# A decoder layer with a mixture of experts on one core: the last token tile's shared expert computed beside the plan, and GpSimd's residual sum placed between row scatters and list scatters

## The chip, the core and the metric

The kernel runs on one core of a Trainium2 chip. The core has five engines that run their own instruction streams and meet only at semaphores: TensorE (PE), VectorE (DVE), ScalarE (ACT), GpSimd (POOL) and SyncE (SP), which here only issues DMAs. The metric is the device time of one execution in microseconds, as the median over runs. TensorE's clock has two levels, 1.2 and 2.4 GHz; the profile's granted clock tells them as 0.50 and 1.00.

## The reference, cut to what matters

4096 tokens (64 sequences of 64) of width 256 pass through self attention, cross attention over a context, and this feed-forward block, each with a residual sum:

```python
h = _rmsnorm(hidden_states, norm_w)            # hidden_states: layernorm of x
x = h.reshape(-1, Hd)
routed = _moe_core(x, gate_w, w13, w2)         # 32 experts, top 4 of each token
shared = jax.nn.silu(x @ shared_gate_w) * (x @ shared_up_w) @ shared_down_w
out = residual + (routed + shared).reshape(B, S, Hd)
```

In `_moe_core` each token takes the four experts of highest gate score, and each expert has a buffer of 1024 rows, filled in the order of tokens. `shared` is the shared expert, which every token passes.

## The kernel before

The work has three stages. The first handles 32 token tiles of 128 tokens in a software pipeline of 37 steps. In step n each engine does, in an order written out by hand, one part of several tiles: A0, A1, A2 (self attention and norms of tiles n, n-1, n-2), T1, T2 (cross attention of tiles n-3, n-4) and C (feed-forward head of tile n-5). Step 36 has only part C of the last tile, 31; steps 34 and 35 have only a few parts, so little is left there to lie beside part C. Each `st.wait(name, lag)` waits until the semaphore `name` counts the tile at that lag.

Part C of a tile runs like this. DVE adds the last projection to the residual row (L943), takes statistics, makes the normed `y` (L959) and the row of hidden values `hrow` (L972). PE transposes it (L504) into `hT`. Then come the shared expert's gate and up products on PE (L574, 8 matmul records, bank TB) and the router logits (L509 with `w_gate`, same bank). ACT computes a sigmoid in three passes, `eg`, `gs`, `eg` (L817 to L821). DVE takes the top values of the logits (L1031), `gs` (L1033), the indices (L1035), `dl` (L1036), `act_s` (L1038), `topf` (L1040), the one-hot `oh` (L1042) and `mask_h` (L1048). PE multiplies `act_s` by the down weights (L636) and then counts earlier tokens of each expert (L641, L642). DVE forms `pk` (L1062), adds the shared expert's output to the residual (L1064), updates `seen` (L1067), and after some small operations on four columns writes `slot` (L1101), the row numbers at which the tile's four copies are to be stored.

GpSimd's part of a step is, in this order: add `y` to the tile's residual row (L1283, semaphore `res_ok`, for which DVE's `pk` waits), add a bias to the row of tile n-2 (L1286), wait for `slot`, then issue four indirect DMAs that scatter the tile's hidden rows to `expert_rows` (L1268, row scatters) and four that scatter the tokens' numbers to `token_lists` (L1275, list scatters). So the sum for tile t+1 stands behind all eight scatters of tile t.

The second stage is the plan, between pipeline and experts. PE sums the experts' counts from `seen` (L663), PE and DVE build a table of the row tiles (L665 to L675), and DVE writes `eid` (L1130), the number of the expert of each row tile. SP waits for `eid` and for all row scatters (L436), loads the first four row tiles (L440), waits for all list scatters (L445) and loads the lists (L446). DVE meanwhile waits for a small table, `spare`, which GpSimd writes after its last scatter (L1296), and does four small operations with it (L1132 to L1138).

The third stage has 160 row tiles: transpose (L504 into TA or TB by turns), expert products (L708, L719) on PE, SiLU on ACT, copies and products on DVE, and a scatter of each result by GpSimd (L1314). A last loop over the 32 token tiles gathers four results for each token and adds them to the residual.

Of the kernel before, what the change touches and what calls it, by code (L numbers as in the profile page):

```python
# [28 lines left out]
P = 128  # L29
L = 64  # L30
D = 256
# [14 lines left out]
def decoder_layer_kernel(nc, a, out):  # L46
# [24 lines left out]
    with ExitStack() as ctx:  # L71
# [410 lines left out]
        def _(pe):  # L482
# [28 lines left out]

            def scores(st, first, last):
# [30 lines left out]
            def step(st):  # L543
# [133 lines left out]

            def list_sums():
# [48 lines left out]
        def _(act):  # L727
# [39 lines left out]

            def step(st):
# [45 lines left out]
                if st.on(C):  # L814

                    st.wait("gu_ps", C)
                    A_(eg[:], TB[:, 0:P], ACT.Exp, scale=-1.0).then_inc(s["eg_ok"], 1)  # L817
                    st.wait("eg_ok", C)
                    A_(gs[:], eg[:], ACT.Ln, bias=ones[:, 0:1]).then_inc(s["lne_ok"], 1)
                    st.wait("lne_ok", C)  # L820
                    A_(eg[:], gs[:], ACT.Exp, scale=-1.0).then_inc(s["sig_ok"], 1)  # L821
# [31 lines left out]


# [26 lines left out]
        def _(v):  # L881
# [56 lines left out]
            def step(st):  # L938
# [89 lines left out]
                if st.on(C):  # L1028

                    st.wait("eg_ok", C)  # L1030
                    nc.vector.max(top[:], TB[:, D:D + E]).then_inc(s["top_ok"], 1)  # L1031
                    st.wait("sig_ok", C)
                    tt(gs[:], TB[:, 0:P], eg[:], ALU.mult).then_inc(s["gs_ok"], 1)  # L1033
# [3 lines left out]
                    st.wait("gs_ok", C)  # L1037
                    tt(act_s[:], TB[:, P:2 * P], gs[:], ALU.mult).then_inc(s["act_ok"], 1)  # L1038
# [17 lines left out]
                if st.on(C):  # L1056
                    st.wait("ew_ok", C)
                    nc.vector.reciprocal(rs[:], es[:]).then_inc(s["rs_ok"], 1)
                    st.wait("dn_ps", C)
                    st.wait("res_ok", C)  # L1060
# [3 lines left out]
                    tt(row(st, C), row(st, C), TB[:, 0:D], ALU.add).then_inc(s["acc_ok"], 1)  # L1064
# [65 lines left out]
            nc.vector.tensor_copy(eid[:, 0:MT], S[0:2, 1, 0:MT]).then_inc(s["eid_ok"], 1)  # L1130
            v.wait_ge(s["spare_ok"], 1)
# [8 lines left out]
            link()  # L1140
            def step2(st):
# [248 lines left out]
```

## Time and profile before

| what | value |
| --- | --- |
| runs of the kernel before | 1020.46, 1020.39, 1015.22 us; median 1020.39 us |
| the profiled execution's own time | 1020.43 us |
| its span in the profile | 1018.6 us |
| mean granted TensorE clock | 0.921 |
| busy: PE, DVE, ACT, POOL | 863.3, 734.9, 500.2, 459.1 us |

The span runs from the first to the last instruction, and 1.8 us of the execution's own time lie around it. The first stage goes from the start to about 676 us, the plan to about 690 us, the row tiles to about 945 us, and the last loop to the end. A busy time is the sum of an engine's instruction records and says nothing of who waits for whom; for that there are the chain of waits and the timeline. The number behind `x` in a row is the count of instructions, and the brackets say how long the engine was idle before and what released it.

### The profile page before, as it was taken

To read this page: it belongs to the slowest core of one execution; us is meant where nothing else is said; L and a number is where in the kernel's file an instruction comes from. 1 tells how busy PE (TensorE), PEld (TensorE's weight loads), DVE (VectorE), ACT (ScalarE), POOL (GpSimd) and SP (SyncE) were. 2 spreads that over 40 slices of the span, in tenths; PEclk is the share of its full clock that TensorE was granted. 3 is DMA by queue.
4 is the path that set the end of the run, shared out by engine and by line. 5 is a ranking of instruction groups with operands and counts; after the bars stand their busy time and mean duration, and the time that the engine had idled before them with its cause. 6 is when DMAs were issued, how large, how long until landed. Compare 5 with 4: busy or idle time off the path is not lost.

```text
span 1018.6 us, 39309 instructions
## 1 busy us (share of the span) xinstructions
PE 863.3 (85%) x14715; PEld 728.5 (72%) x14715; DVE 734.9 (72%) x2231; ACT 500.2 (49%) x1478; POOL 459.1 (45%) x516
## 2 busy tenths in 40 slices
PE   2888988999999999999999997749999999999000
PEld 2666777777878788787787875538999999899000
DVE  3245877888888888888888887636666666565698
ACT  2444544555655656556565653214555555555000
POOL 4000334554545536455354554664666666566100
PEclk9888999999999999999999999558999999999555
DMA  9999664111111111111111122415555555554797
GB/s 316 427 422 416 199 153 153 49 35 31 47 35 44 39 30 50 35 44 38 31 50 34 44 66 64 126 44 143 172 171 168 172 172 172 159 170 151 259 319 267
DMA packets 82629, 140.50 MB, mean 138 GB/s; under 512 B 14097, under 2 KB 66961, under 8 KB 80401
## 3 DMA queue, kind: packets, MB, share of 16 engines
q1 hardware_dynamic: 59984, 65.55, 21.8%
q0 software_dynamic: 17920, 37.84, 10.9%
q10 hardware_dynamic: 4544, 34.64, 8.2%
q8 instruction: 121, 1.98, 1.0%
q14 instruction: 60, 0.48, 0.2%
HBM read 62.29 MB, written 75.69 MB: 135 GB/s over the span
## 4 chain that ended last, share of the span: by engine, by line
PE 65%; issue 12%; POOL 8%; DVE 8%; DMA 3%; ACT 2%; ACTq 1%; DVEq 0%; SPq 0%; another core or an unknown queue 0%; POOLq 0%
PE TA L509 9%; PE S L509 8%; POOL results L1314 6%; PE QQ L529 5%; PE QQ L538 5%; PE KK L538 5%; PE KK L518 4%; PE S L592 3%; PE QQ L708 3%; PE KK L708 3%; PE TB L574 3%; PE S L719 3%; DVE w L1209 3%; PE S L625 2%; PE QQ L504 2%
## 5 line engine op out<-in xcount | busy, mean ns | idle before, releaser
L1268 POOL DMA_INDIRECT expert_rows<-hrow,slot x128 | 124.0, 969 | 246.1 <-DVE slot L1101 205.9
L1314 POOL DMA_INDIRECT results<-v_s,rows_u x160 | 153.4, 959 | 104.4 <-issue 84.2
L1275 POOL DMA_INDIRECT token_lists<-tid,slot x128 | 125.5, 981 | 39.0 <-issue 39.0
L719 PE MATMUL S<-w,ao 128*128 x320 | 96.4, 383 | 0.3 <-DVE ao L1164 0.3
L708 PE MATMUL QQ<-kblk,pr_t 128*128 128x128 f32 x640 | 85.5, 277 | 1.3 <-DVE kblk L1159 1.3
L708 PE MATMUL KK<-kblk,v_t 128*128 128x128 f32 x640 | 84.9, 276 | 0.0
L708 PEld LDWEIGHTS QQ<-kblk,pr_t 128*128 128x128 f32 x640 | 78.6, 194 | 1.6 <-DVE kblk L1159 1.6
L708 PEld LDWEIGHTS KK<-kblk,v_t 128*128 128x128 f32 x640 | 78.2, 193 | 0.2
L529 PE MATMUL QQ<-pr_t,v_s 32*32 32x32 f32 x4096 | 61.1, 198 | 19.7 <-issue 10.5
L750 ACT COPY pr_t<-w 128x512 f32 x80 | 49.5, 618 | 54.8 <-issue 42.4
L529 PEld LDWEIGHTS QQ<-pr_t,v_s 32*32 32x32 f32 x4096 | 49.1, 109 | 35.8 <-issue 17.5
L518 PEld LDWEIGHTS KK<-w 32*32 32x32 f32 x4096 | 43.0, 106 | 41.9 <-issue 41.6
L750 ACT COPY v_t<-w 128x512 f32 x80 | 49.5, 619 | 41.4 <-issue 41.3
L1170 DVE COPY v_s<-S 128x256 f32<-128x256 f32 x160 | 66.5, 416 | 4.3 <-DMA results<-v_s,rows_u 3.7
L509 PE MATMUL TA<-w,c_t 128*128 128x512 f32 x128 | 68.0, 657 | 0.4 <-issue 0.4
L538 PEld LDWEIGHTS QQ<-xT,w 128*128 128x128 f32 x512 | 65.0, 199 | 2.6 <-ACT xT L750 0.8
L538 PE MATMUL QQ<-xT,w 128*128 128x128 f32 x512 | 65.2, 283 | 0.5 <-ACT xT L750 0.5
L538 PE MATMUL KK<-xT,w 128*128 128x128 f32 x512 | 62.7, 275 | 1.6 <-issue 1.2
L1286 POOL TENSOR_TENSOR resid<-resid,b_x 128x256 f32<-128x256 f32 x32 | 23.4, 732 | 84.8 <-ACT x1n L763 84.8
L538 PEld LDWEIGHTS KK<-xT,w 128*128 128x128 f32 x512 | 59.9, 192 | 1.9 <-issue 1.9
L1164 DVE TENSOR_TENSOR ao<-QQ,ao 128x128 f32<-128x128 f32 x80 | 23.3, 292 | 46.9 <-ACT ao L867 46.8
L1164 DVE TENSOR_TENSOR ao<-KK,ao 128x128 f32<-128x128 f32 x80 | 23.3, 292 | 46.5 <-ACT ao L867 46.4
(221 smaller groups left out, 2087.8 us busy)
## 6 DMA issues: line engine op xcount, KB each, us to landing
expert_rows<-resid ACTq DMA_DIRECT2D x16, 2048.0 KB, 32.7
soft<-expert_rows SPq DMA_DIRECT2D x160, 128.0 KB
w<-results SPq DMA_DIRECT2D x32, 512.0 KB, 4.7
w<-in_w SPq DMA_DIRECT2D x5, 2048.0 KB
c_t<-in_ctxT SPq DMA_DIRECT2D x32, 128.0 KB
out<-soft SPq DMA_DIRECT2D x32, 128.0 KB, 3.5
results<-v_s,rows_u POOLq DMA_INDIRECT x160
expert_rows<-hrow,slot POOLq DMA_INDIRECT x128
```

Of the source, the lines that this page charges most:

```text
L509: last = mm(bank, lhs[:, k, :], w[:, k], start=(k == 0 and not biased), stop=(k == KC - 1))
L518: done = mm(KK[r, c * PADW:(c + 1) * PADW], q_t[r, c].rearrange("p h t -> p (h t)"), k_t[r, c].rearrange("p h t -> p (h t)"), start=True, ...
L529: done = mm(QQ[r, c * PADW:(c + 1) * PADW], v_s[r, st.par(T2), c, :], pr_t[r, c, :], start=True, stop=True)
L538: last = mm(bank[:, (f * KC + c) * P:(f * KC + c + 1) * P], w_f[:, n + f, k, c * P:(c + 1) * P], xT[:, k, :], start=(k == 0), stop=(k == K ...
L708: last = mm(bank[:, half * P:(half + 1) * P], stage[st.par(1)][:, k, half * FF:(half + 1) * FF], xgT[:, st.par(1), k, :], start=(k == 0), ...
L719: mm(S[:, st.par(2, 4), 0:D], ag[:, st.par(2), :], w2[:, bass.ds(e, 1), :].rearrange("p o d -> p (o d)"), start=True, stop=True).then_inc( ...
L750: nc.scalar.copy(dst_, src).then_inc(s[done], 1)
L1164: tt(ag[:, st.par(1), :], (QQ, KK)[st.par(1)][:, FF:2 * FF], sg[:, st.par(1), :], ALU.mult).then_inc(s["ag_ok"], 1)
L1170: nc.vector.tensor_copy(eo[:, st.par(2, 4), :], S[:, st.par(2, 4), 0:D]).then_inc(s["eo_ok"], 1)
L1268: gp.indirect_dma_start(out=expert_rows_d, out_offset=bass.IndirectOffsetOnAxis(ap=slot[:, st.par(C), k:k + 1], axis=0), in_=hrow[:, st.pa ...
L1275: gp.indirect_dma_start(out=list_d, out_offset=bass.IndirectOffsetOnAxis(ap=slot[:, st.par(C), k:k + 1], axis=0), in_=tid[:, st.par(C), k: ...
L1314: gp.indirect_dma_start(out=results_d, out_offset=bass.IndirectOffsetOnAxis(ap=rows_u[:, st.tile(SCATTER):st.tile(SCATTER) + 1], axis=0), ...
```

## The change

It has two parts.

The first concerns only the last token tile. In step 36 PE no longer computes the shared expert's gate and up products, nor its down product; ACT leaves out the sigmoid, and DVE leaves out `gs`, `act_s` and the sum to the residual. DVE's maximum now waits for the logits themselves (`gu_ps`) and no longer for ACT's first pass, and `pk` of that tile waits neither for the down product nor for GpSimd's sum (`res_ok`). The left-out work comes later: PE's gate and up products after the table's products, the down product after them, ACT's sigmoid after the pipeline, DVE's two products after `eid`, and the sum to the residual after the four operations with `spare`. Ahead of the second row tile's transpose, which uses the bank TB, PE waits for that sum (`acc_ok`).

The second concerns every token tile. GpSimd's list scatters of a tile move from the end of its step into the next step, behind the sum for the next tile (`res_ok`) and ahead of the bias sum. After the pipeline the lists of tile 31 follow.

```diff
@@ TensorE
+            def shared():
+                for f in range(2):
+                    for k in range(KC):
+                        last = mm(TB[:, f * P:(f + 1) * P], w_sgu[:, k, f, :], hT[:, k, :],
+                                  start=(k == 0), stop=(k == KC - 1))
+                return last
...
                 if st.on(C):
                     st.wait("hT_ok", C)
-                    for f in range(2):
-                        for k in range(KC):
-                            mm(TB[:, f * P:(f + 1) * P], w_sgu[:, k, f, :], hT[:, k, :],
-                               start=(k == 0), stop=(k == KC - 1))
+                    if st.n < STEPS - 1:
+                        shared()
...
                 if st.on(C):
-                    st.wait("act_ok", C)
                     st.wait("topi_ok", C)
-                    mm(TB[:, 0:D], act_s[:], w_sd[:], start=True, stop=True).then_inc(s["dn_ps"], 1)
+                    if st.n < STEPS - 1:
+                        st.wait("act_ok", C)
+                        mm(TB[:, 0:D], act_s[:], w_sd[:], start=True, stop=True).then_inc(s["dn_ps"], 1)
...
             last.then_inc(s["table_ps"], 1)
 
+            pe.wait_ge(s["pk_ok"], NT)
+            shared().then_inc(s["gu_ps"], 1)
+            pe.wait_ge(s["act_ok"], NT)
+            mm(TB[:, 0:D], act_s[:], w_sd[:], start=True, stop=True).then_inc(s["dn_ps"], 1)
+
...
                     pe.wait_ge(g_in[st.par(0, 4)], st.dma(0, 4))
+                    if st.n == 1:
+                        pe.wait_ge(s["acc_ok"], NT)
...
@@ ScalarE
             pipeline(act, step)
 
+            act.wait_ge(s["gu_ps"], NT + 1)
+            sigmoid(NT)
...
@@ VectorE
-                    st.wait("eg_ok", C)
+                    if st.n < STEPS - 1:
+                        st.wait("eg_ok", C)
+                    else:
+                        st.wait("gu_ps", C)
                     nc.vector.max(top[:], TB[:, D:D + E]).then_inc(s["top_ok"], 1)
...
-                    st.wait("dn_ps", C)
-                    st.wait("res_ok", C)
+                    if st.n < STEPS - 1:
+                        st.wait("dn_ps", C)
+                        st.wait("res_ok", C)
                     st.wait("pos_ps", C)
...
             nc.vector.tensor_copy(eid[:, 0:MT], S[0:2, 1, 0:MT]).then_inc(s["eid_ok"], 1)
+            v.wait_ge(s["sig_ok"], NT)
+            tt(gs[:], TB[:, 0:P], eg[:], ALU.mult).then_inc(s["gs_ok"], 1)
+            v.wait_ge(s["gs_ok"], NT)
+            tt(act_s[:], TB[:, P:2 * P], gs[:], ALU.mult).then_inc(s["act_ok"], 1)
             v.wait_ge(s["spare_ok"], 1)
...
             link()
+            v.wait_ge(s["dn_ps"], NT)
+            v.wait_ge(s["res_ok"], NT)
+            tt(resid[:, NT - 1, :], resid[:, NT - 1, :], TB[:, 0:D], ALU.add).then_inc(s["acc_ok"], 1)
+
             def step2(st):
...
@@ GpSimd
                     st.wait("y_ok", C)
                     tt(row(st, C), row(st, C), y[:], ALU.add).then_inc(s["res_ok"], 1)
+                if st.on(C + 1):
+                    enter(st, C + 1, range(TOPK))
                 if st.on(A2):
                     st.wait("x1n_ok", A2)
                     tt(row(st, A2), row(st, A2), b_x[:, 3, :], ALU.add).then_inc(s["bo_ok"], 1)
...
                     enter_rows(st, range(TOPK))
-                    enter(st, range(TOPK))
 
             pipeline(g, step)
+            enter(Step(g, STEPS // 2, STEPS % 2), C + 1, range(TOPK))
```

The line numbers of the changed file are higher than those of the kernel before: L1268 becomes L1300, L1275 becomes L1307, L1283 becomes L1315, L1286 becomes L1320, L1296 becomes L1330.

Three places show what moved. First GpSimd, the end of the pipeline, from the bias sum of step 33 on. Before:

```order
L1286 TENSOR_TENSOR resid<-resid,b_x 128x256
L1268 DMA expert_rows<-hrow,slot 49152x256 x4
L1275 DMA token_lists<-tid,slot 49152x1 x4
L1283 TENSOR_TENSOR resid<-resid,y 128x256
L1268 DMA expert_rows<-hrow,slot 49152x256 x4
L1275 DMA token_lists<-tid,slot 49152x1 x4
L1283 TENSOR_TENSOR resid<-resid,y 128x256
L1268 DMA expert_rows<-hrow,slot 49152x256 x4
L1275 DMA token_lists<-tid,slot 49152x1 x4
L1283 TENSOR_TENSOR resid<-resid,y 128x256
L1268 DMA expert_rows<-hrow,slot 49152x256 x4
L1275 DMA token_lists<-tid,slot 49152x1 x4
```

After:

```order
L1320 TENSOR_TENSOR resid<-resid,b_x 128x256
L1300 DMA expert_rows<-hrow,slot 49152x256 x4
L1315 TENSOR_TENSOR resid<-resid,y 128x256
L1307 DMA token_lists<-tid,slot 49152x1 x4
L1300 DMA expert_rows<-hrow,slot 49152x256 x4
L1315 TENSOR_TENSOR resid<-resid,y 128x256
L1307 DMA token_lists<-tid,slot 49152x1 x4
L1300 DMA expert_rows<-hrow,slot 49152x256 x4
L1315 TENSOR_TENSOR resid<-resid,y 128x256
L1307 DMA token_lists<-tid,slot 49152x1 x4
L1300 DMA expert_rows<-hrow,slot 49152x256 x4
L1307 DMA token_lists<-tid,slot 49152x1 x4
```

Each sum with `y` now stands between the row scatters and the list scatters of the tile before it, and the row scatters of tile 31 follow the list scatters of tile 30 with no sum between.

Second PE, from the last tile's transpose to the first two row tiles (`soft` is the buffer of the loaded rows). Before:

```order
L504 MATMUL TB<-ident,hrow 128x128 x2
L574 MATMUL TB<-hT,w_sgu 128x128 x4
L509 MATMUL TB<-w_gate,hT 128x32 x2
L636 MATMUL TB<-w_sd,act_s 128x256
L641 MATMUL TB<-mask_h,before 128x32
L642 MATMUL TB<-seen,ones_h 128x32
L663 MATMUL TA<-ones_h,seen 32x1
```

After, with the end of the plan:

```order
L504 MATMUL TB<-ident,hrow 128x128 x2
L509 MATMUL TB<-w_gate,hT 128x32 x2
L647 MATMUL TB<-mask_h,before 128x32
L648 MATMUL TB<-seen,ones_h 128x32
L669 MATMUL TA<-ones_h,seen 32x1
...
L679 MATMUL S<-c_t,ecol 2x160 x2
L681 MATMUL S<-c_t,ones 128x160 x2
L515 MATMUL TB<-hT,w_sgu 128x128 x4
L687 MATMUL TB<-w_sd,act_s 128x256
L504 MATMUL TA<-ident,soft 128x128 x2
```

The gate and up products and the down product went from in front of the count to behind the table.

Third DVE, the end of the plan after the change (before, the rows with `gs`, `act_s` and `resid` were not there):

```order
L1154 CAST eid<-S 2x160
L1156 TENSOR_TENSOR gs<-TB,eg 128x128
L1158 TENSOR_TENSOR act_s<-TB,gs 128x128
L1160 TENSOR_SCALAR b_x<-S 128x160
L1161 TENSOR_SCALAR last_j<-jcol 128x2
L1163 TENSOR_TENSOR b_x<-b_x 128x160
L1166 TENSOR_SCALAR past<-expert_row,ecol,last_j 128x32 x2
L1171 TENSOR_TENSOR resid<-resid,TB 128x256
L1191 COPY kblk<-TA 128x256
L1191 COPY kblk<-TB 128x256
```

The sum to the residual stands behind the operations with `spare` and ahead of the first row tile's copy.

## Rows read from the trace of the kernel before

**Rows 1.** The page: the chain that ended last, by engine.
```profile
PE 65%; issue 12%; POOL 8%; DVE 8%; DMA 3%; ACT 2%; ACTq 1%; DVEq 0%; SPq 0%; another core or an unknown queue 0%; POOLq 0%
```

**Rows 2.** Timeline of one full step; columns: start us, us, engine, line, operation.
```profile
354.84 0.80 DVE L1036 TENSOR_SCALAR dl<-top 128x4 f32<-128x4 f32 x1
354.86 0.73 POOL L1286 TENSOR_TENSOR resid<-resid,b_x 128x256 f32<-128x256 f32 x1
...
355.94 0.29 DVE L1042 TENSOR_TENSOR oh<-expert_row,topf 128x128 f32<-128x128 f32 x1
...
356.26 0.38 DVE L1048 TENSOR_REDUCE mask_h<-oh 128x32 bf16<-128x128 f32 x1
...
357.07 0.18 PE L641 MATMUL TB<-mask_h,before 128*128 128x32 bf16 x1
```

**Rows 3.** Waits over the whole span: us in total, times, longest us.
```profile
POOL expert_rows L1268 <- DVE slot L1101: 205.9, 31, 9.6
```

**Rows 4.** Timeline of step 34 (tile 29), 643 to 647 us.
```profile
643.94 0.96 POOL L1275 DMA_INDIRECT token_lists<-tid,slot  x1 [0.30 <-issue]
...
644.26 0.79 DVE L1040 CAST topf<-topi 128x4 f32<-128x4 uint32 x1
...
644.93 0.73 POOL L1283 TENSOR_TENSOR resid<-resid,y 128x256 f32<-128x256 f32 x1
...
646.28 0.21 PE L641 MATMUL TB<-mask_h,before 128*128 128x32 bf16 x1 [1.20 <-DVE mask_h L1048]
```

**Rows 5.** Lines L1040 and L1042, 640 to 662 us: ns min/median/max, first and last start.
```profile
L1040 DVE CAST topf<-topi x2: 756/773/790, 644.3 to 659.7; 128x4 f32<-128x4 uint32 x2
L1042 DVE TENSOR_TENSOR oh<-expert_row,topf x2: 739/740/740, 645.1 to 660.5; 128x128 f32<-128x128 f32 x2
```

**Rows 6.** Line L1283, whole span: who waited for it (us, times).
```profile
  DVE pk L1062: 2.7, 2
```

**Rows 7.** Timeline from the last tile to the row tiles, 662 to 691 us.
```profile
664.52 0.98 POOL L1268 DMA_INDIRECT expert_rows<-hrow,slot  x1 [3.49 <-DVE slot L1101]
...
668.04 2.07 PE L574 MATMUL TB<-hT,w_sgu 128*128 128x128 f32 x8 [0.46 <-ACT hT L750]
...
668.48 0.96 POOL L1268 DMA_INDIRECT expert_rows<-hrow,slot  x1 [0.30 <-issue]
...
672.26 0.96 POOL L1275 DMA_INDIRECT token_lists<-tid,slot  x1 [0.31 <-issue]
...
672.63 0.16 DVE L1040 CAST topf<-topi 128x4 f32<-128x4 uint32 x1
...
675.34 0.29 DVE L1062 TENSOR_TENSOR pk<-oh,TB 128x128 f32<-128x128 f32 x1 [1.74 <-POOL resid L1283]
...
681.65 0.96 POOL L1268 DMA_INDIRECT expert_rows<-hrow,slot  x1 [0.30 <-issue]
...
684.08 0.31 DVE L1130 CAST eid<-S 2x160 int32<-2x160 f32 x1 [2.69 <-PE S L675]
...
687.68 0.28 POOL L1296 IOTA b_x<- 128x160 f32 x1
...
688.72 0.51 DVE L1138 TENSOR_SCALAR past<-expert_row,ecol,last_j 128x32 f32<-128x32 f32 x2
...
690.13 0.69 PE L504 MATMUL TB<-ident,soft 128*128 128x128 f32 x2 [0.55 <-DMA soft<-expert_rows]
...
690.83 0.38 SPq L446 DMA_DIRECT2D c_t<-token_lists  x1
```

**Rows 8.** Waits of SP's queue, 600 to 700 us: us in total, times, longest.
```profile
SPq L436 <- DMA expert_rows<-hrow,slot: 36.1, 1, 36.1
...
SPq L445 <- DMA token_lists<-tid,slot: 1.2, 1, 1.2
...
SPq L439 <- DVE eid L1130: 0.3, 1, 0.3
```

**Rows 9.** Window 646 to 693 us: busy us of each engine, PEclk, DMA share, GB/s.
```profile
646.00:693.00 47.00, 26.47 (x275) 19.69 (x276) 21.42 (x96) 9.03 (x26) 24.98 (x27) 0.50 0.34 93
```

More of the change, by code:

```diff
@@ L766, in tiles, with sigmoid @@
                 return bank.rearrange("p (k t) -> p k t", t=P)
+            def sigmoid(number_):
+                A_(eg[:], TB[:, 0:P], ACT.Exp, scale=-1.0).then_inc(s["eg_ok"], 1)
+                act.wait_ge(s["eg_ok"], number_)
+                A_(gs[:], eg[:], ACT.Ln, bias=ones[:, 0:1]).then_inc(s["lne_ok"], 1)
+                act.wait_ge(s["lne_ok"], number_)
+                A_(eg[:], gs[:], ACT.Exp, scale=-1.0).then_inc(s["sig_ok"], 1)
             def step(st):
@@ L813, in step @@
                     normal(xn, row(st, A0), mv_a, r_a, st, "a", A0)
-                if st.on(C):
+                if st.on(C) and st.n < STEPS - 1:
                     st.wait("gu_ps", C)
-                    A_(eg[:], TB[:, 0:P], ACT.Exp, scale=-1.0).then_inc(s["eg_ok"], 1)
-                    st.wait("eg_ok", C)
-                    A_(gs[:], eg[:], ACT.Ln, bias=ones[:, 0:1]).then_inc(s["lne_ok"], 1)
-                    st.wait("lne_ok", C)
-                    A_(eg[:], gs[:], ACT.Exp, scale=-1.0).then_inc(s["sig_ok"], 1)
+                    sigmoid(st.tile(C) + 1)
                 if st.on(A2):
@@ L1028, in step @@
                 if st.on(C):
-                    st.wait("eg_ok", C)
+                    if st.n < STEPS - 1:
+                        st.wait("eg_ok", C)
+                    else:
+                        st.wait("gu_ps", C)
                     nc.vector.max(top[:], TB[:, D:D + E]).then_inc(s["top_ok"], 1)
-                    st.wait("sig_ok", C)
-                    tt(gs[:], TB[:, 0:P], eg[:], ALU.mult).then_inc(s["gs_ok"], 1)
+                    if st.n < STEPS - 1:
+                        st.wait("sig_ok", C)
+                        tt(gs[:], TB[:, 0:P], eg[:], ALU.mult).then_inc(s["gs_ok"], 1)
                     st.wait("top_ok", C)
@@ L1036, in step @@
                     ts(dl[:], top[:, 0:TOPK], top[:, 0:1], None, ALU.subtract).then_inc(s["dl_ok"], 1)
-                    st.wait("gs_ok", C)
-                    tt(act_s[:], TB[:, P:2 * P], gs[:], ALU.mult).then_inc(s["act_ok"], 1)
+                    if st.n < STEPS - 1:
+                        st.wait("gs_ok", C)
+                        tt(act_s[:], TB[:, P:2 * P], gs[:], ALU.mult).then_inc(s["act_ok"], 1)
                     st.wait("topi_ok", C)
@@ L1063, in step @@
                        ).then_inc(s["pk_ok"], 1)
-                    tt(row(st, C), row(st, C), TB[:, 0:D], ALU.add).then_inc(s["acc_ok"], 1)
+                    if st.n < STEPS - 1:
+                        tt(row(st, C), row(st, C), TB[:, 0:D], ALU.add).then_inc(s["acc_ok"], 1)
                     st.wait("pk_ok", C)
@@ L1130, in _ @@
             nc.vector.tensor_copy(eid[:, 0:MT], S[0:2, 1, 0:MT]).then_inc(s["eid_ok"], 1)
+            v.wait_ge(s["sig_ok"], NT)
+            tt(gs[:], TB[:, 0:P], eg[:], ALU.mult).then_inc(s["gs_ok"], 1)
+            v.wait_ge(s["gs_ok"], NT)
+            tt(act_s[:], TB[:, P:2 * P], gs[:], ALU.mult).then_inc(s["act_ok"], 1)
             v.wait_ge(s["spare_ok"], 1)
@@ L1270, in enter_rows, with enter @@
                         in_=hrow[:, st.par(C), :], in_offset=None).then_inc(h_sent[st.par(C)], 16)
-            def enter(st, ks):
+            def enter(st, lag, ks):
                 for k in ks:
                     gp.indirect_dma_start(
-                        out=list_d, out_offset=bass.IndirectOffsetOnAxis(ap=slot[:, st.par(C), k:k + 1], axis=0),
-                        in_=tid[:, st.par(C), k:k + 1], in_offset=None).then_inc(sent[st.par(C)], 16)
+                        out=list_d, out_offset=bass.IndirectOffsetOnAxis(ap=slot[:, st.par(lag), k:k + 1], axis=0),
+                        in_=tid[:, st.par(lag), k:k + 1], in_offset=None).then_inc(sent[st.par(lag)], 16)
             def step(st):
@@ L1287, in step @@
                 if st.on(C):
-                    if st.fixed and st.n == C:
+                    if st.n == C:
                         g.wait_ge(z_in, 16 * FILLS)
```

1 line of the change is left out of this document (added).

## The prediction

> **What bounds the kernel now.** I read four views, from coarse to fine. The chain that ended last puts 65% of the span on PE and 8% each on POOL and DVE [rows 1]. So what the change does off PE counts only where PE itself waits. The list of waits shows where that can't be: in 31 steps POOL stands idle for the tile's slots, 205.9 us in all or 6.6 us a step [rows 3]. In a full step POOL thus has time to spare, and its order should matter little. The line of POOL's sum with `y` says that DVE's `pk` waited for it only twice, 2.7 us together [rows 6]. One of the two is the last tile, 1.74 us [rows 7]; the other, 2.7 - 1.74 = 0.96 us, lies in step 33. So I looked closely at the steps in which the pipeline drains, and at the plan.
>
> There the reader is to see three things. In step 34, DVE's cast `topf` takes 0.79 us. It ends at 645.05, while POOL's last list scatter ends at 644.90; right behind it stands POOL's sum [rows 4]. The one-hot `oh` that follows takes 0.74 us. Both are as long in step 35 [rows 5]. Where no sum of POOL is near, `topf` takes 0.16 us [rows 7] and `oh` 0.29 us [rows 2]. PE waits 1.20 us for `mask_h`, which comes out of them [rows 4], so this stretch is on the path. Second, the last tile's `pk` waits for a POOL sum that stands behind four list scatters [rows 7]. Third, SP starts to load rows when two things are there: the last row scatter, whose wait ends first, and 0.3 us later `eid` [rows 8], done at 684.08 + 0.31 = 684.39 [rows 7]. The scatter's record ends at 681.65 + 0.96 = 682.61, its data were there at about 684.39 - 0.3 = 684.09, so it lands some 1.5 us after its record. The two paths are almost equally long, and a gain needs both shorter.
>
> **The change, part by part.** The sum is made against the profiled execution, 1020.43 us, which is the median of the three runs (1020.39) to 0.04 us.
>
> *Full steps (tiles 0 to 27).* POOL issues the same ten instructions. The sum with `y` comes some 5 us earlier, the lists 0.74 us later, and the bias sum again behind all eight scatters. What can change is where the bias sum falls on DVE. Today both sums lie side by side, and `dl` is stretched to 0.80 us until the bias sum ends at 355.59 [rows 2]. Between a sum and a scatter the gap isn't shown, since today a scatter after a sum always waits for slots. A scatter behind a scatter has a gap of 0.30 us; the first one after `slot` starts some 0.8 us after it. With 0.3 the bias sum ends at about the same time. Each 0.1 us more moves `dl`, `oh` and `mask_h` by as much. `mask_h` ends at 356.64 and PE needs it at 357.07 [rows 2], so 0.4 us of slack cover this. I take zero. If that cover were gone, each of some 27 steps would pay the excess (a rival below).
>
> *Step 33 (tile 28).* `pk` comes up to 0.96 us earlier. But the next DVE operations wait for PE's scores, and the bias sum now falls on the small sum `seen`, with both operands in SBUF like `oh`. Bounds: 0.5 us gained, 0.3 us lost; I take 0.
>
> *Steps 34 and 35 (tiles 29, 30).* POOL's sum moves ahead of the four list scatters, by 4 x 1.26 = 5 us, to where DVE waits for PE. Saved: for tile 29 (0.79 - 0.16) + (0.74 - 0.29) = 1.08 us, for tile 30 (0.76 - 0.16) + (0.74 - 0.29) = 1.05 us [rows 2, 5, 7]. PE waits for it, so both count: **2.1 us**. Bounds: 0.9 us, if only `oh` is freed, and 2.1 us.
>
> Here the list scatters will lie on `topf` and `oh`. The row that bears on it is the last tile's: `topf` at 672.63 runs in 0.16 us inside a list scatter that lasts from 672.26 to 673.22 [rows 7]. So scatters alone don't hold it. The Trainium skill, "SBUF — State Buffer", section on the two separate sides, says that the port pair DVE shares with GpSimd is an exclusive lock, held for the whole instruction, and that a cast of the two-port kind or an operation with two SBUF inputs is fully blocked behind a GpSimd operation. The trace agrees for sums (0.74 instead of 0.29 us); applied to a scatter's whole record it would leave tiles 29 and 30 their long `topf`, which is a rival below.
>
> *The last tile and the plan, path of `eid`.* The removed products took 2.07 us [rows 7] of PE ahead of the logits. DVE's start drops ACT's first pass, and `gs` and `act_s`, some 0.5 us, and `pk` no longer waits 1.74 us. Together 4.3 us. POOL's sum may now fall on this tile's `topf` and `oh`, and take back up to 1.1 us. So `eid` is ready at 680.1 to 681.2 instead of 684.4.
>
> *The same, path of the scatters.* POOL now decides. Its four row scatters of tile 30 run from 664.52 to 668.48 + 0.96 = 669.44 [rows 7]. Then the sum, 0.74 us, and eight scatters of 1.26 us: 669.44 + 0.74 + 10.1 = 680.3. The slots of tile 31 are there well before its turn. Landing 1.5 us later gives 681.8, against 684.4 today: 2.6 us. From this I take off 0.4 us for the gap after the sum: **2.2 us**. Bounds: 0.5 us and 2.7 us. The lower end comes from the lists: the last list scatter's record ends before 687.68, and SP's wait for it ends 3.1 us later, at 690.8 [rows 7, 8]. If tile 31's rows, now right behind tile 30's lists, land as late, 1.7 us of the gain are lost.
>
> *The moved work.* PE's gate and up products (2.07 us at this clock), ACT's three passes, DVE's two products and the down product (together some 5.5 us) begin behind the table at about 680.3 and end near 686. PE stands idle there until the first rows arrive, so it costs nothing. The new wait at the second row tile: DVE's sum is queued behind `spare`, which POOL writes after its last scatter. Today the operations with it end at 688.72 + 0.51 = 689.23; with the sum, 0.42 us, that is 689.65, and PE starts the transpose at 690.13 [rows 7]. POOL's last scatter, `spare` and the rows all move by the same 2.2 us, so 0.5 us of cover stay. What would be late next is that sum. Behind PE's wait stand all later row tiles, so a miss would count in full; I price it at 0 to 0.5 us and take 0.
>
> *Row tiles and last loop.* Nothing in them changed, and lists, `spare` and rows all come earlier together, so the gain is carried to the end. TensorE's granted clock is at 0.50, the 1.2 GHz level, from 646 to 693 us [rows 9]; it rose about 3 us after the row tiles' work had begun. A rise that comes later against the work costs half of the delay: 0 to 1.5 us, and as much can be won in the drain. I take none.
>
> **Sum:** 0 + 0 + 2.1 + 2.2 = 4.3 us, so 1020.43 - 4.3 = 1016.1, rounded **1016 us**, 0.4% less.
>
> **The rivals.**
> *A. The full steps pay (slower).* The bias sum now comes behind a sum, four scatters and their gaps. If the gap after the sum is 0.8 us, as after a wait, and the lists are stretched once more, `dl` ends 0.7 us later, 0.3 us past PE's slack of 0.4. That is 27 x 0.3 = 8 us lost, less 4.3: 1024 us. It decides from a delay of 0.4 us on; break-even is 0.56 us. For it: `dl` already is stretched by the sums [rows 2]. Against it: the gap between scatters is 0.30 us, and nothing in POOL's work grew.
> *B. Only part comes through.* Tile 31's rows land late behind the lists (-1.7), or list scatters hold `topf` (0.63 + 0.60 = 1.2 less). By the skill's lock, read for a scatter's whole record, it is the latter. Gain 2.6 to 3.1, with both 1.4: 1017 to 1019 us, middle 1018. Against it: `topf` at 672.63.
> *C. More comes through.* PE's shorter waits keep its clock at the 2.4 GHz level for another stretch of the drain, or step 33 gains too. Products of steps 34 and 35 would run at half their time. Price 2 to 4 us more: 1012 to 1014 us. For it: PE's wait of 1.20 us ends at 646.28 [rows 4], and the clock is down from 646 on [rows 9]. Against it: PE stays idle for longer than it works there.
>
> **How the numbers follow.** Forecast 0.62, A 0.07, B 0.20, C 0.11. The forecast's own bounds, terms added, are 0.9 + 0.5 = 1.4 us and 0.5 + 2.1 + 2.7 = 5.3 us of gain; 1.5 us of clock on each side make it 1014 to 1018 in the likely part. The three runs shown differ by 5 us, so a median can lie 1 or 2 us aside. The range, 1012 to 1019 us, leaves out A and the ends of C. A difference of 0.5%, 5.1 us, is about what a measurement of this kernel can tell from none. More than that is gained in C and in about a third of the forecast by clock and run scatter: 0.11 + 0.22 = 0.33. Slower by as much needs A with a delay of some 0.75 us or more: 0.04. Within 0.5%: 0.63.
>
> **What would show it.** In the changed profile: `topf` at 0.16 and `oh` at 0.29 us in steps 34 and 35; no wait of `pk` for POOL; SP's row wait ending last, after `eid`, near 680 us (2.1 us of the drain and 2.2 of the plan off 684.4); PE's second row transpose released by the load and not by DVE's sum; and the full steps as long as before. Wrong would be: longer full steps with PE waiting for `mask_h` (A), a long `topf` under a list scatter or more than 1.5 us of landing (B), or PE's clock at 1.00 after 646 us (C).

## The result and the profile after

The changed kernel takes **1010.16 us** as the median of 20 runs (1004.98 to 1014.14), the kernel before 1016.0 us in its 20 runs beside them (1010.31 to 1026.04). The ratio is 0.9946, 95% interval 0.9925 to 0.9968: 5.5 us, 0.5% faster. Three things came apart from the forecast: the base, the usual full step, and the size of one term. The gain itself was forecast well: 4.3 us against 5.5, with 3.3 to 7.6 us in the interval.

The page of the changed kernel, whose profiled execution took 1008.70 us: its span, the busy line and the chain that ended last by engine, to be held against [rows 1].

```profile
span 1006.2 us, 39308 instructions
...
PE 855.4 (85%) x14715; PEld 725.4 (72%) x14715; DVE 738.7 (73%) x2231; ACT 500.8 (50%) x1478; POOL 460.3 (46%) x516
...
PE 75%; DVE 8%; issue 8%; POOL 4%; ACT 2%; DMA 2%; ACTq 1%; DVEq 0%; another core or an unknown queue 0%; POOLq 0%
```

The shares of the chain differ even between two executions of the kernel before ("issue" 12% in the one shown, 8% in a second), so they tell little. I cut the span at four events instead: DVE's `slot` of tiles 0, 27 and 30, and the end of SP's wait for the rows. A usual step is one of the equal steps between slots that each kernel has in plenty.

| us | before | after |
| --- | --- | --- |
| usual full step | 17.90 | 17.76 |
| slot 0 to slot 27 | 503.50 | 499.55 |
| slot 27 to slot 30 (the drain) | 45.80 | 43.47 |
| slot 30 to SP's rows (the plan) | 20.50 | 17.95 |
| slot 30 to the second row tile's transpose | 26.58 | 23.67 |
| slot 27 to the second row tile's transpose | 72.38 | 67.14 |
| from there to the end | 328.5 | 327.5 |

The timeline of the drain and the plan after the change, line numbers of the changed kernel; it answers to [rows 4, 5, 7].

```profile
633.71 0.98 POOL L1307 DMA_INDIRECT token_lists<-tid,slot  x1 [0.17 <-issue]
...
637.07 0.16 DVE L1062 CAST topf<-topi 128x4 f32<-128x4 uint32 x1
...
637.27 0.29 DVE L1064 TENSOR_TENSOR oh<-expert_row,topf 128x128 f32<-128x128 f32 x1
...
656.06 0.96 POOL L1300 DMA_INDIRECT expert_rows<-hrow,slot  x1 [3.08 <-DVE slot L1125]
...
660.83 0.74 POOL L1315 TENSOR_TENSOR resid<-resid,y 128x256 f32<-128x256 f32 x1
...
661.09 0.52 DVE L1057 TENSOR_SCALAR dl<-top 128x4 f32<-128x4 f32 x1
...
662.81 0.29 DVE L1085 TENSOR_TENSOR pk<-oh,TB 128x128 f32<-128x128 f32 x1 [0.28 <-PE TB L648]
...
671.12 1.91 PE L515 MATMUL TB<-hT,w_sgu 128*128 128x128 f32 x8
671.37 0.31 DVE L1154 CAST eid<-S 2x160 int32<-2x160 f32 x1 [2.68 <-PE S L681]
...
676.61 0.28 POOL L1330 IOTA b_x<- 128x160 f32 x1
...
678.76 0.66 PE L504 MATMUL TB<-ident,soft 128*128 128x128 f32 x2 [0.60 <-DVE resid L1171]
```

`topf` and `oh` of tile 29 are short, and those of tile 30 too. `pk` of the last tile waits for the count on PE (L648) and no longer for POOL. `eid` is done at 671.37 + 0.31 = 671.68. SP's wait for the rows ends at 673.04, so POOL's path now decides, as forecast. POOL goes from its sum to the next scatter in 0.17 us, less than from scatter to scatter (0.30 us). PE's left-out products start at 671.12, before `eid`, and lie in a gap.

SP's waits in the same stretch, as in [rows 8]; the wait for `eid` is gone.

```profile
SPq L436 <- DMA expert_rows<-hrow,slot: 33.0, 1, 33.0
...
SPq L445 <- DMA token_lists<-tid,slot: 0.5, 1, 0.5
```

### The profile page after: what moved, and what is told of

It is laid out like the page before. It is cut to its first block, busy times and chain, and to the rows that moved or that the text cites. A ratio compares the mean times of both kernels' runs of the same rounds, so it can differ in the third digit from the quotient of the medians.

```text
span 1006.2 us, 39308 instructions
## 1 busy us (share of the span) xinstructions
PE 855.4 (85%) x14715; PEld 725.4 (72%) x14715; DVE 738.7 (73%) x2231; ACT 500.8 (50%) x1478; POOL 460.3 (46%) x516
## 4 chain that ended last, share of the span: by engine, by line
PE 75%; DVE 8%; issue 8%; POOL 4%; ACT 2%; DMA 2%; ACTq 1%; DVEq 0%; another core or an unknown queue 0%; POOLq 0%
PE TA L509 9%; PE S L509 8%; PE QQ L545 6%; PE QQ L721 6%; PE KK L721 6%; PE KK L545 5%; PE S L732 5%; PE QQ L536 5%; PE KK L525 4%; PE S L597 3%; DVE w L1241 3%; PE TB L515 3%; POOL results L1348 2%; PE TB L504 2%; PE S L630 2%
## 5 line engine op out<-in xcount | busy, mean ns | idle before, releaser
L1300 POOL DMA_INDIRECT expert_rows<-hrow,slot x128 | 123.8, 967 | 241.3 <-DVE slot L1125 208.3
L1307 POOL DMA_INDIRECT token_lists<-tid,slot x128 | 125.3, 979 | 34.7 <-issue 34.7
L525 PEld LDWEIGHTS KK<-w 32*32 32x32 f32 x4096 | 43.5, 108 | 43.7 <-issue 43.3
L536 PE MATMUL QQ<-pr_t,v_s 32*32 32x32 f32 x4096 | 57.4, 196 | 19.1 <-issue 10.0
L1320 POOL TENSOR_TENSOR resid<-resid,b_x 128x256 f32<-128x256 f32 x32 | 23.5, 735 | 80.6 <-ACT x1n L776 80.0
L525 PE MATMUL KK<-w 32*32 32x32 f32 x4096 | 51.9, 196 | 7.3 <-issue 7.2
```

The costliest lines, as they stand in the source:

```text
L525: done = mm(KK[r, c * PADW:(c + 1) * PADW], q_t[r, c].rearrange("p h t -> p (h t)"), k_t[r, c].rearrange("p h t -> p (h t)"), start=True, ...
L536: done = mm(QQ[r, c * PADW:(c + 1) * PADW], v_s[r, st.par(T2), c, :], pr_t[r, c, :], start=True, stop=True)
L1300: gp.indirect_dma_start(out=expert_rows_d, out_offset=bass.IndirectOffsetOnAxis(ap=slot[:, st.par(C), k:k + 1], axis=0), in_=hrow[:, st.pa ...
L1307: gp.indirect_dma_start(out=list_d, out_offset=bass.IndirectOffsetOnAxis(ap=slot[:, st.par(lag), k:k + 1], axis=0), in_=tid[:, st.par(lag) ...
```

## Where a full step got shorter

The forecast had the full steps at zero, so this came first. I lined up PE's groups of a step by their distance from `slot`. All but one keep their length. The one is the second group of 64 small products with `pr_t`, 6.9 us after `slot`. Two usual steps, before (tile 24) and after (tile 22), PE's group and POOL's rows around it:

```profile
567.21 0.96 POOL L1275 DMA_INDIRECT token_lists<-tid,slot  x1 [0.30 <-issue]
568.04 0.96 PE L529 MATMUL QQ<-pr_t,v_s 32*32 32x32 f32 x64
568.48 0.96 POOL L1275 DMA_INDIRECT token_lists<-tid,slot  x1 [0.31 <-issue]
```

```profile
525.39 0.74 POOL L1315 TENSOR_TENSOR resid<-resid,y 128x256 f32<-128x256 f32 x1
526.30 0.98 POOL L1307 DMA_INDIRECT token_lists<-tid,slot  x1 [0.17 <-issue]
526.47 0.84 PE L536 MATMUL QQ<-pr_t,v_s 32*32 32x32 f32 x64
527.59 0.96 POOL L1307 DMA_INDIRECT token_lists<-tid,slot  x1 [0.30 <-issue]
```

0.96 against 0.84 us: this is 0.12 of the 0.14 us by which the usual step got shorter. Before, a scatter starts 0.44 us into the group. In the changed kernel the next one starts after it. Over 27 usual steps 0.14 us would make 3.8 us. But only about half of the steps are usual ones, and the stage as a whole doesn't show the gain: from slot 0 to slot 27 the two traces of the kernel before take 503.50 and 496.63 us, the three of the changed kernel 499.55, 502.66 and 503.47 us.

## The experiments

**The kernels again, and each part alone.** Two are the kernels before and after, unchanged. `shared_only` is the first part of the change without the second, `lists_only` the reverse. The edit of the first is this, beside the changed kernel:

```diff
-                if st.on(C + 1):
-                    enter(st, C + 1, range(TOPK))
...
                     enter_rows(st, range(TOPK))
+                    enter(st, range(TOPK))
...
             pipeline(g, step)
-            enter(Step(g, STEPS // 2, STEPS % 2), C + 1, range(TOPK))
```

> The kernel before, unchanged, timed against itself. Theory S (the absolute time missed because executions of one kernel scatter): ratio 1.000 with an interval that holds 1; the profiled execution may lie several us from 1018.6, and the difference sits in the full steps (steps of 17.9 us, some a few tenths to 1.3 us longer), not in the drain: slot of tile 27 to slot of tile 30 again 45.8 us, slot of tile 30 to the end of SP's wait for row scatters 20.5 us. Rival G (the full steps really became 0.13 us shorter by the change): here the shortest usual step stays at 17.90 us, as in the profile of before.

> Only the first part of the change: the last tile's shared expert beside the plan, GpSimd's order as before. My theory: the casts and one-hots of tiles 29 and 30 stay long (0.77 and 0.74 us), slot of tile 27 to slot of tile 30 stays 45.8 us. GpSimd still does four row scatters, four list scatters, the sum, four row scatters, now without waiting for the last slots, so slot of tile 30 to the end of SP's row wait is 17.9 us as in the changed kernel (2.9 us less than before). Ratio 0.997. Rival (both parts are needed in the plan, since the sum must stand ahead of the lists): the plan stays near 20.5 us, ratio 1.000. Rival G: steps at 17.90 us here, 17.76 us only with the moved lists.

> Only the second part: list scatters behind the next tile's sum, the shared expert of the last tile where it was. My theory: casts at 0.16 us and one-hots at 0.29 us in tiles 29 and 30, slot of tile 27 to slot of tile 30 1.4 to 2.4 us shorter than 45.8 (43.4 to 44.4); pk of the last tile no longer waits for the sum, which takes 1.7 us off the path to eid, so slot of tile 30 to the start of SP's loads falls by 1.7 us, less than by the whole change (2.9). Ratio 0.996. Rival G (the moved lists shorten every full step): usual step 17.76 us and ratio 0.993. Theory S: the usual step may be either, as in the controls.

> The changed kernel again. Theory S: ratio near 0.996 by the sum of 4.3 us, within 0.993 to 0.998; drain 43.5 us and plan 17.9 us again, since these are fixed by the order of instructions, while the full steps may differ from the first profile by several us in sum. Theory G: the usual full step is 17.76 us again in this profile and ratio 0.992.

| | ratio to before, interval | usual step | slot 27 to 30 | slot 30 to SP's rows |
| --- | --- | --- | --- | --- |
| before again | 1.0001 (0.9973 to 1.0029) | 17.90 | 44.42 | 20.41 |
| shared_only | 0.9989 (0.9962 to 1.0016) | 17.90 | 45.15 | 18.10 |
| lists_only | 0.9931 (0.9904 to 0.9959) | 17.76 | 43.34 | 19.16 |
| after again | 0.9971 (0.9939 to 1.0003) | 17.77 | 43.10 | 17.89 |

The shorter step belongs to the moved lists alone. The plan gets 2.3 us shorter by the first part alone, 1.3 by the second, 2.5 by both: they don't add up. And the drain of the kernel before is 44.42 in its second execution, not 45.80. There tile 30's `oh` takes 0.29 us and only tile 29's 0.71: POOL's sum falls on them in one execution and misses them in another. In the ratios, the two parts together come out no better than the lists alone: the intervals overlap.

Where the whole change gains is seen best from slot 27 to the second row tile's transpose. This stretch takes 72.38 and 70.24 us in the two traces of the kernel before, and 67.14, 66.79 and 66.89 us in three of the changed kernel (the third is `after2` below): 4.4 us less in the mean. PE's granted clock differs there from one execution to the next, 0.62 and 0.61 before and 0.64, 0.68 and 0.68 after, so a part of this could be clock. But `ct_after` (below), which has the same order of work in this stretch, takes 67.7 us at a clock of 0.61, and `ct_before`, with the order of the kernel before, 72.1 us at 0.60. So most of the gain doesn't hang on the clock.

**The place of the list scatters.** `lists_split` puts two of the four ahead of the sum with `y` and two behind it, so that one starts under the `pr_t` group again. `lists_late` puts all four behind the bias sum, so that none is near.

```diff
+                if st.on(C + 1):
+                    enter(st, C + 1, range(2))
...
                 if st.on(C + 1):
-                    enter(st, C + 1, range(TOPK))
+                    enter(st, C + 1, range(2, TOPK))
```

```diff
-                if st.on(C + 1):
-                    enter(st, C + 1, range(TOPK))
                 if st.on(A2):
                     st.wait("x1n_ok", A2)
                     tt(row(st, A2), row(st, A2), b_x[:, 3, :], ALU.add).then_inc(s["bo_ok"], 1)
+                if st.on(C + 1):
+                    enter(st, C + 1, range(TOPK))
```

> The changed kernel with two of a tile's four list scatters ahead of the next tile's sum and two behind it. In the six profiles so far the usual full step took 17.90 us with the lists ahead of the sum and 17.76 us behind it, and the whole difference lies in one group of PE, the second 64 small products with pr_t (0.96 against 0.83 us, 6.9 us after slot was written). Theory W (that group pauses when list scatters run under it; ahead of it there are two of them in the kernel before): with two lists ahead the group has the same scatters under it as before, takes 0.96 us again, and the usual step is 17.90 us. Rival D (the step is shorter because the sum with y comes off DVE's operations at the step's end): the sum comes at 8.3 us after slot instead of 11.0, far from dl, so the step is 17.76 us. In the drain both expect short casts and one-hots in tiles 29 and 30 (the sum lies where DVE waits) and the last plan as in the changed kernel, 17.9 us from slot of tile 30 to the end of SP's row wait.

> The changed kernel with the list scatters behind the bias sum as well. They then start about 12.2 us after slot and end just ahead of the next row scatters. Theory W: no scatter runs under PE's second group, which takes 0.75 us or less (0.68 is the shortest seen), so the usual step is 17.6 to 17.7 us, unless the later groups of small products (0.75 us today, with POOL idle under the last of them) now pause in its place, which would give 17.8 to 17.9. Rival D: 17.76 us again. The drain's last steps have no bias sum and stay as in the changed kernel.

The group in a usual step of `lists_split` and of `lists_late`:

```profile
567.32 1.00 PE L536 MATMUL QQ<-pr_t,v_s 32*32 32x32 f32 x64
567.84 0.96 POOL L1307 DMA_INDIRECT token_lists<-tid,slot  x1 [0.30 <-issue]
```

```profile
545.30 0.75 PE L536 MATMUL QQ<-pr_t,v_s 32*32 32x32 f32 x64
```

1.00, 0.84 and 0.75 us: with a scatter that starts within the group, with one that started before it, and with none. The usual step of `lists_split` is 17.89 us again although its bias sum stands where the changed kernel has it and its sum with `y` starts 8.3 us after `slot`, far ahead of `dl` (11.6), so it isn't the sums' place on DVE. That a scatter beside these small products makes them pause is shown; by what way it does isn't.

The timed ratios contradict the usual step. `lists_split` came to 0.989 (0.9858 to 0.9923) and `lists_late`, whose usual step is the longest of all with 17.93 us, to 0.9913 (0.9882 to 0.9944). Both were timed again beside the changed kernel.

> The changed kernel with two list scatters ahead of the sum with y and two behind it, timed again beside the changed kernel. If the usual full step decides (17.89 against 17.76 us), it is some 3.5 us slower than the changed kernel, ratio to the kernel before near 0.998. If its earlier 0.989 was no chance, it is 0.989 to 0.992 again, and below the changed kernel of the same call: then irregular pauses, not the usual step, decide. One profile: usual step 17.89.

> The changed kernel with the list scatters behind the bias sum, timed again beside the changed kernel. If few irregular steps belong to this order, the stage of the full steps takes 494 to 497 us again with usual steps of 17.93, and the ratio is 0.990 to 0.993, 2 to 4 us below the changed kernel. If that was chance, the stage takes 498 to 505 us and the ratio lies near 0.995, within the changed kernel's interval.

> The changed kernel again, as the partner of the two others. So far its ratio was 0.9946 and 0.9971 in two calls: 0.994 to 0.998 expected, with a usual full step of 17.76 us, 43 to 43.5 us from slot 27 to slot 30, and 17.9 us from slot 30 to the end of SP's wait for the rows.

The changed kernel came to 0.996 (0.9932 to 0.9987), `lists_split` to 0.9895 (0.986 to 0.9931), `lists_late` to 0.9897 (0.9854 to 0.994), 1007.38 and 1008.52 against 1014.62 us. **Both beat the kernel before by 1%, and the changed kernel timed beside them by 0.6 to 0.7%** (6 runs of each; with `lists_late` the intervals still touch). For `lists_late` the stage shows how. From slot 4 to slot 26 it takes 394.3 and 394.4 us, the changed kernel 397.6, 401.2 and 400.0, the kernel before 401.1 and 400.0. Of its 22 steps 20 and 19 are within 0.05 us of the usual one, of the changed kernel's 12, 13 and 11, of the kernel before's 8 and 9. So for `lists_late` the *irregular* steps are what the time hangs on. For `lists_split` no stage explains it (398.3 and 400.2 us here). What `lists_late` gains in the group it pays back earlier in the step: PE pauses for 0.26 to 0.39 us at 2.9 us after `slot` in nearly every step.

**What makes a step irregular.** One of 19.59 us, tile 13 of the changed kernel (third trace, `slot` at 362.86), PE's score products and SP's load of a context tile:

```profile
374.11 0.37 SPq L379 DMA_DIRECT2D c_t<-in_ctxT  x1
...
377.67 0.70 PE L525 MATMUL KK<-w 32*32 32x32 f32 x58
380.00 0.26 PE L525 MATMUL KK<-w 32*32 32x32 f32 x6 [1.63 <-issue]
```

PE stops for 1.63 us ahead of the last 6 of 64 like products and waits for nothing that the profile names. In the trace before, the pause in the same step also comes with 6 left. So it hangs on a place in PE's program. The DMA records show what may lie there: queue 8 brings instructions in packets of 16 KB (121 in the span, while PE's 29,430 profiled instructions make 115 blocks of 256). In this step one starts 14.8 us after `slot` and 1.0 us later it is there; PE goes on 1.3 us behind it. In the same step of `lists_late` one starts at 12.3. The DMA view of the 4.3 us from slot + 11.6 in both, first the changed kernel, then `lists_late` (`late2`) (busy tenths of the DMA engines in 40 slices, then packets, MB and share of each queue; q1 carries SP's loads, q0 GpSimd's scatters):

```profile
DMA  0000103499531000000131402203180010000000
...
q1 hardware_dynamic: 272, 0.13, 17.9%
q8 instruction: 1, 0.02, 1.5%
q0 software_dynamic: 32, 0.00, 0.6%
```

```profile
DMA  0000029468641000100000000000100000000000
...
q1 hardware_dynamic: 272, 0.13, 11.1%
q8 instruction: 1, 0.02, 2.2%
q0 software_dynamic: 67, 0.00, 1.2%
```

The 272 packets of `c_t` are the same. In the changed kernel they come in two parts, the second some 1.7 us behind the first: the last list scatter's 32 packets start 0.3 us ahead of them (in the kernel before 0.9 us ahead). In `lists_late` the scatters start behind them. Over 20 steps the load of `c_t` takes 2.25 to 2.58 us in the median in each of the ten traces of the other orders, and 0.86 and 0.85 us in its two traces, where PE has no such pause at L525. (Three of the 20 loads take 1.6 to 2.5 us there too; in each of them an instruction packet starts with the load.) Step 26 shows the same more plainly. After the changed kernel's `slot` at 590.78 SP loads expert weights, 1 MB in 1040 packets, and PE pauses; in `split2` (`slot` at 592.35) it doesn't:

```profile
593.68 0.37 SPq L403 DMA_DIRECT2D w<-in_w  x1
...
601.55 0.45 PE L597 MATMUL S<-qf,kblk 32*128 32x64 f32 x7 [1.62 <-issue]
```

```profile
595.25 0.37 SPq L403 DMA_DIRECT2D w<-in_w  x1
...
600.66 1.12 PE L597 MATMUL S<-qf,kblk 32*128 32x64 f32 x32
```

In the first the instruction packet starts at slot + 8.3, when the last weights are through, in the second at slot + 5.4, among them. The step takes 20.84 and 17.65 us. Of 14 traces three had the packet at 5.4 to 6.3 us and a step of 17.5 to 17.7; eleven had it at 7.6 to 8.7, a pause of 0.9 to 1.9, and a step of 19.2 to 21.4. That PE waits for the packet is read from these times and not tested by itself. It fits the pauses of 0.35 us or more in steps 8, 13, 19, 24 and 26 at these groups: in all traces PE goes on 1.0 to 1.5 us behind a packet's end. It doesn't fit the pauses at L525 in steps 4, 5 and 11, where PE goes on anywhere from 0.7 us ahead of a packet's end to 0.9 us behind it, nor most of those of 0.4 to 0.95 us at the first `pr_t` group, which end 3 us or more behind one. Their cause is open. The Trainium skill, "Runtime: NRT & Kernel Launch", section on instruction fetch mechanics, says that the sequencer draws its program in 16 KiB blocks of 256 instructions by a DMA queue of its own, which is mostly hidden. By the packets' size and roughly by their count the trace agrees; the pause of 1.62 us in step 26 speaks against "hidden" where such a block meets a data transfer.

So I took the meeting of `c_t`'s load with the scatters away by itself: SP issues `c_t`'s load behind the next slots, when no scatter is under way, in the changed kernel (`ct_after`) and in the kernel before (`ct_before`).

```diff
                     sp.wait_ge(s["kv_ps"], st.n - 3)
+                    if st.n >= 7:
+                        sp.wait_ge(s["slot_ok"], st.n - 6)
                     load_c(st.n)
```

> The changed kernel, and SP issues the load of the context tile c_t about 6.5 us later in a step, just behind the next slots instead of 11.3 us after the last ones, where no scatter's packets are under way. Theory Q: in all orders but lists_late this load meets the last list scatter's packets, takes 2.3 to 2.6 us instead of 0.86, and holds up PE's next instruction load, so that PE pauses ahead of its score products (L525) some 16 us after the slots. Then here the load takes 0.9 us, those pauses are gone (5 with 4.1 us in the changed kernel's second trace), at least 18 of 22 steps last 17.76 us, tiles 4 to 26 take 391 to 394 us instead of 400, and the ratio is 0.985 to 0.990. Rival F: the pauses hang on the place in PE's program alone, or on the place of the list scatters, and stay where they are; tiles 4 to 26 take 397 to 402 us and the ratio is 0.994 to 0.998.

> The kernel before with the same later load of c_t and nothing else. Theory Q: usual step 17.9 us as before, at least 18 of 22 steps within 0.05 of it, tiles 4 to 26 in 394 to 396 us instead of 400 to 401, ratio 0.993 to 0.996. Rival F: no difference, tiles 4 to 26 in 399 to 402 us, ratio 0.998 to 1.002.

| us | c_t's load | steps near the usual one, of 22 | slot 4 to 26 | slot 0 to 4 | ratio, interval |
| --- | --- | --- | --- | --- | --- |
| ct_after | 0.73 to 1.71 | 15 | 395.8 | 86.1 | 0.9949 (0.9916 to 0.9981) |
| ct_before | 0.68 to 1.64 | 18 | 395.3 | 87.3 | 1.0065 (1.0033 to 1.0097) |

Where it was aimed, theory Q holds for the kernel before (394 to 396 us expected), and in part for the changed one (391 to 394 expected), which keeps five pauses at the score products (L525, here L527) of 0.30 to 0.64 us. In these five steps the instruction packet takes 1.5 to 2.4 us although `c_t` is long through, so the meeting with `c_t` is one cause and not the only one. The whole time didn't follow, and my ratios were wrong for both, for `ct_before` with the wrong sign. The first four steps take some 5 to 6 us more than the mean of the twelve other traces (79 to 84 us), which cancels the gain. SP's queue is in order and also brings the expert weights in these steps, so they come later behind the new wait; that this is the cost I infer from the place alone. Against the mean of the two traces of the kernel before, `ct_before` gains 5.2 us in the aimed stage and loses 7.0 us in the first four steps. The rest, 4.5 us, lies in stretches that differ as much between executions of one kernel (1.7 us ahead of slot 0, 2.1 in step 26, 0.7 from slot 27 to 30); one trace doesn't tell whether the edit has a part in it.

**Rows ahead of lists in the plan.** `rows_first` puts tile 31's row scatters ahead of tile 30's lists, since rows decide SP's wait, and `spare` ahead of both lists. On DVE the two left-out products move behind the operations with `spare` (not shown in this diff).

```diff
-                if st.on(C + 1):
+                if st.on(C + 1) and st.n < STEPS - 1:
                     enter(st, C + 1, range(TOPK))
...
-            enter(Step(g, STEPS // 2, STEPS % 2), C + 1, range(TOPK))
+            g.wait_ge(s["Q_cp"], NT)
             gp.iota(spare, pattern=[[P, MT]], base=SPARE, channel_multiplier=1, **small).then_inc(s["spare_ok"], 1)
+            for n in (STEPS - 1, STEPS):
+                enter(Step(g, n // 2, n % 2), C + 1, range(TOPK))
```

> The changed kernel with three moves in the plan: row scatters of tile 31 ahead of the list scatters of tile 30, the table spare written ahead of the lists, and DVE's two shared products behind the operations with spare. My theory says that in the changed kernel GpSimd's queue ends the wait for rows (slot of tile 30 to the end of SP's row wait 17.9 us, with eid ready 1.3 us earlier). Here the last row scatter should end about 670 and land at 671.4 in the changed kernel's clock, so eid (671.7 there) decides: 16.6 us from slot of tile 30, 1.3 us less, and the first transpose of the second row tile earlier by 1.0 to 1.3 us. Rival L (the lists' later arrival or DVE's sum to the residual takes its place): the second row tile's transpose gains under 0.5 us, or PE waits at the fifth row tile for the lists. Timed ratio 0.990 to 0.997 in any case; one microsecond is below what it can tell, so the verdict rests on the profile.

Slot 30 to SP's rows fell from 17.95 to 16.19 us, and `eid` decides there as expected. But rival L came too: SP's next wait, for the lists, grew from 0.5 to 5.1 us, and so the lists were loaded late (into the tile `c_t`). DVE turns them into numbers (L1176) ahead of the third row tile's copy `kblk`, for which PE waits. SP's wait, then DVE and PE of `rows_first`:

```profile
SPq L445 <- DMA token_lists<-tid,slot: 5.1, 1, 5.1
...
694.49 0.29 DVE L1176 CAST c_t<-c_t 128x256 f32<-128x256 int32 x1 [4.54 <-DMA c_t<-token_lists]
...
695.58 2.08 PE L721 MATMUL QQ<-kblk,pr_t 128*128 128x128 f32 x8 [3.96 <-DVE kblk L1191]
```

In the changed kernel the same cast starts at 681.68, 2.92 us behind the second row tile's transpose, and DVE doesn't wait for it; here it starts 7.55 us behind it. From the fourth to the fifth row tile's transpose it takes 8.8 us against 2.5. From the second row tile to the end it takes 333.8 us against 327.5, and the ratio is 0.9992 (0.996 to 1.0024). The 1.8 us gained were paid for with 6.3.

## Why the prediction was right or wrong, point by point

- **The base, 1020.43 us: wrong, and the step that put the time outside the range.** It was taken as typical because the three runs shown had their median there. Twenty runs have theirs at 1016.0, 4.4 us lower. A forecast gain of 4.3 us from there would have been 1011.7, already below the range's lower end of 1012, against 1010.16 measured. The text allowed "1 or 2 us" for this; the twenty runs of one kernel differ by 9 to 16 us. How far off the base was is in part luck: the kernel before had medians of 1017.1 to 1019.1 us at its four later timings, and the changed kernel 1015.78 and 1014.62 us at its two, both within the range forecast.
- **The gain, 4.3 us: right.** From slot 27 to the second row tile the mean over the traces is 4.4 us shorter. The three ratios, 0.9946, 0.9971 and 0.996, make 5.5, 2.9 and 4.1 us, but the interval of the second reaches 1.0003.
- **Full steps at zero: wrong for the usual step, not shown wrong for the stage.** A usual step lost 0.14 us; the irregular steps differ by more than the 3.8 us that this could make in 27 steps, and the stage's traces overlap. I looked only for DVE's operations that share time with POOL's sums, and not for PE's small products beside POOL's scatters.
- **Steps 33 to 35, 2.1 us: right in kind.** `topf` and `oh` are at 0.16 and 0.29 us, and slot 27 to 30 took 2.3 us less than in the trace shown. But the kernel before doesn't lose it in each execution: against the kernel before's second one (44.42) the gain is 1.0 us.
- **The plan, 2.2 us: right in kind, too small.** The scatters' path decides, `pk` waits for no sum, and `eid` comes first, at 671.68. From slot 30 SP's rows come 2.55 us earlier, the second row tile 2.9, just past the bound of 2.7. The path of `eid` got shorter by the 4.3 us forecast: from slot 30 to its end 20.84 us before, 16.59 after. The 0.4 us taken off for the gap after a sum weren't there: it is 0.17 us, shorter than the 0.30 between scatters.
- **POOL's sum on the last tile: came, and cost what was bounded.** It stretched `dl` to 0.52 us and `oh` to 0.35, and not `topf` (0.16).
- **The moved work at zero: right in the sum, wrong in the cover.** PE's second row transpose is released by DVE's sum and not by the load. But it starts 4.72 us after SP's issue (674.04) against 4.75 before, so the two ended together: the 0.5 us of cover were nil.
- **Rival A:** the usual full step did not get longer. **Rival B:** neither half came. `topf` of tile 29 (637.07) lies in a list scatter's record (636.26 to 637.22) and takes 0.16 us, so the lock, read for a scatter's whole record, isn't borne out; and tile 31's rows behind tile 30's lists landed as the forecast had it. **Rival C:** the clock is 0.54 on average from 639.9 to 681.6 us, the stretch that answers to [rows 9], which had 0.50. It can carry only a small part of the gain, as `ct_after` shows at 0.61. The time came out below C's for another reason, the base.

## What to carry to other kernels

A gain of 0.5% can be forecast, but not the time that comes of it, from a few runs' time: take the base from many runs and cut the traces at events, since the stages repeat to 0.1 us in a usual step while the whole scatters by 1%. When a kernel's steps are long strings of tiny products, look for pauses that the profile puts down to "issue" and at what transfers run beside the instruction queue; here `lists_late` gained more from fewer of them than the usual step changed. And a path that is freed in an in-order queue, such as SP's, pays only as far as the next wait in that queue is freed too.

## What the runs showed of the hardware that I had not expected

- 64 products of 32x32 take 0.75 us alone, 0.84 us when an indirect scatter of GpSimd started just before them, and 0.96 to 1.00 us when one starts within them (usual steps; by which way, no run shows).
- A load of 128 KB (272 packets) takes 0.86 us in the median with no scatter beside it, and 2.3 to 2.6 us when 32 packets of 4-byte writes start 0.2 to 0.9 us ahead of it.
- A 16 KB packet of the instruction queue took 0.9 us at the least and up to 4.2 us. One due beside 1 MB of weights began 7.6 to 8.7 us into the step in 11 of 14 traces, where PE paused for 0.9 to 1.9 us, and 5.4 to 6.3 us in the other three, where it didn't.
- After a GpSimd operation on tensors the next indirect DMA starts in 0.17 us, after another indirect DMA in 0.30 us.
